# A three-block graph network on one core: weights loaded in earlier stages, 128-partition loads, and work moved between engines in the graph attention

## The chip, the core and the metric

The kernel runs on one core of one Trainium2 chip. The core has four compute engines, each with an instruction queue of its own: TensorE (PE, matrix products and transposes), VectorE (DVE), ScalarE (ACT) and GpSimd (POOL). A fifth queue, SyncE (SP), issues most of the transfers between HBM and on-chip memory. Each engine works through its queue in program order; order between engines is made by semaphores, numbers that one engine raises and another waits for. The metric is device time of one execution in microseconds; lower is better.

## The reference

The input is 1,250 nodes with 512 features, 20,000 edges (`src`, `dst`). Four blocks follow each other, each applied to a layernormed `x` and added to `x`:

```
x = x + sage(layernorm(x), src, dst)              # mean over the edges' sources, two 512x512 products, layernorm
x = x + ffn(layernorm(x))                         # attention, layernorm, 8 experts
x = x + gat(layernorm(x), src, dst)               # 8 heads
x = x + last(layernorm(x))                        # 7 small products, rounding

# ffn: 8 heads of 64
o = softmax(q @ k.T / 8) @ v @ Wo + bo
h = layernorm(x + o) * ln1_g + ln1_b
probs = softmax(h @ gate_W + gate_b)              # the expert with the largest share gets the node
out = max(probs) * (gelu(h @ W1[e] + b1[e]) @ W2[e] + b2[e])

# gat, for each head, an edge from s to t:
Wx = x @ Ws + Wb
score = leaky_relu(Wx[t] @ a_w[:64] + Wx[s] @ a_w[64:] + a_b, 0.2)
out[t] = sum over edges of softmax(score over the edges into t) * Wx[s]
```

## The kernel before

The program is a row of stages, each with a block of code for every engine; a stage begins when all engines have ended the one before. Nodes lie in T = 10 tiles of P = 125 rows; the 512 features make C = 4 blocks of 128. `QUADS` groups the tiles as 4, 4 and 2.

`index_edges`, `count_edges` and `sage` turn the edges into a matrix that counts the edges between each pair of nodes, and compute the first block. Logarithms of the counts go to HBM as `log_rows`, 1,250 x 1,250; no edge becomes a very low number.

`attention` runs 40 steps (4 pairs of heads by 10 tiles of queries). PE makes scores, transposes the probabilities in five groups and multiplies them by the values; ScalarE and VectorE share the copies out of PSUM. The output is `keep.o`.

`routing` transposes `keep.o`, multiplies by Wo (`project`, L1041), and lets VectorE add the residual and normalise tile by tile: statistics, then subtract and scale (`rstd` comes from GpSimd), then two more instructions for `ln1_g` and `ln1_b` (L1120, L1121). Its weights are loaded by SyncE at the stage's start, on the semaphore `w_in`; GpSimd adds the bias `bo` to `keep.y` there. PE then transposes the normalised tiles by groups (`turn`) and multiplies by the gate's weights (`gate`). Tokens are sorted by expert into slots of 128 rows.

`experts` loops over pairs of experts, PE doing up and down products slot by slot; SyncE loads weights one expert ahead into two buffers.

`gat_inputs` loads the weights of the graph attention, gathers the experts' outputs (`got`, indirect DMAs from GpSimd, one for each tile), adds them, and normalises. VectorE first folds the vectors `a_w` into the weights (`w_a`, L1506): eight multiplications and eight reductions. After VectorE has normalised all tiles of a group, PE transposes them (`turn_rows`) and, when all are turned, multiplies by `w_a`: the two halves of each edge's score for each node. These go to HBM as `halves` and, times 0.2, as `fifths`.

`gat` runs N = 40 steps: i is a pair of heads, t a tile of 125 target nodes, n = 10 i + t. SyncE broadcasts the pair's rows of `halves` and `fifths` to 125 partitions (`load_src`, L1584) and loads `logs`, 125 x 1,250, four steps ahead. For each head VectorE adds the tile's own half and takes the larger of the two rows, which is the leaky relu (`leaky`, L1746); then subtracts from the logs and finds the row's extreme (`shifted`, L1753). ScalarE takes exponentials with the row's total (`weight`). PE transposes them (`turn_head` and `turn_tail`, into `gat_heads` and `gat_tail`), ScalarE and VectorE copy, PE multiplies by the source nodes' values (`mix`, L1695) and turns the result back (`turn_back`). VectorE's `finish` takes the maximum of total and 1e-30 (L1760), the reciprocal (L1762), and adds the scaled result to `keep.res` (L1767). The values of the next pair of heads are made during the present one, one tile a step (`products`, L1704): five matmuls, of which one is the bias against a row of ones (L1709); ScalarE copies them from PSUM to `w_now` four tiles at a time (`values`, L1629), which frees the one bank `gat_product` for the next four. The order of all this is written out by hand, in a loop over s with n = s for VectorE's four long instructions, s - 1 for the exponentials, s - 2 for the transposes, s - 3 for `mix` and s - 4 for `finish`:

```
for s in range(2, N + 4):
    if s < N + 2:
        turn_head(s - 2, 0)
    if 3 <= s < N + 3:
        mix(s - 3, 0, 5)
    if s >= 4:
        turn_back(s - 4)
```

`last_mlp` is the fourth block. The functions that the change touches follow.

## Time and profile before

| what | value |
|---|---|
| median of 3 runs | 1915.87 us (1915.05 to 1917.85) |
| profiled execution | 1916.15 us in all, span 1914.4 us, mean granted clock 0.936 |
| busy | PE 87%, DVE 48%, ACT 32%, POOL 4% |
| transfers | 149.60 MB, 78 GB/s on average |

The profile is of one execution, from its first to its last instruction (the span). The stages can be told by the names of their tiles: counting and the first block to 373 us, attention to 791, routing to 893, experts to 1422, the inputs of the graph attention to 1489, the graph attention to 1809, the last block to 1914. In the timeline each line gives the start of a run of equal instructions, how long the run lasts, and the engine, line and tiles; brackets at the end give idle time before it and what ended that. In the windows, each engine's busy time stands with its number of instructions, followed by the granted clock (1.00 is 2.4 GHz, 0.50 is 1.2 GHz), the mean busy share of the 16 DMA engines and the rate.

### The profile page before, as it was taken

The numbers are of one execution on the slowest core, as the hardware profiler recorded it, in microseconds if no ns is written. First come the engines' busy times: TensorE is split into PE (matmuls) and PEld (weight loads), VectorE is DVE, ScalarE is ACT, GpSimd is POOL, SyncE is SP. The second block draws the span as 40 slices with busy tenths as digits, with TensorE's granted clock in tenths as the row PEclk, the third lists the DMA queues.
The fourth block names the chain that finished last, engine by engine and source line by source line (L and its number), as shares of the span: only waits on it lengthen the run. The fifth ranks groups of instructions, "written<-read, shape, count | busy, mean of one in ns | idle before, by whom it ended". The sixth has DMA issues, their size and how long they took to land. (4 is left out here: it accounts for less than half of the span.)

```text
span 1914.4 us, 27122 instructions
## 1 busy us (share of the span) xinstructions
PE 1672.2 (87%) x9341; PEld 1060.6 (55%) x9342; DVE 918.8 (48%) x1850; ACT 603.2 (32%) x1126; POOL 80.8 (4%) x102
## 2 busy tenths in 40 slices
PE   0897999799999999793999999999953869999788
PEld 0565444447676767561444444444422758888645
DVE  3999536625464646372111111111106468999651
ACT  0222321115453545310201101011101357788631
POOL 0000001000000000222000000000020000000020
PEclk9998999899999999885999999999985589999978
DMA  6000120100000000314543247330031333332010
GB/s 198 6 2 17 74 111 1 37 13 1 12 1 12 2 1 1 139 78 156 205 192 115 108 160 274 154 115 11 17 69 29 115 131 136 132 131 104 11 50 4
DMA packets 80339, 149.60 MB, mean 78 GB/s; under 512 B 28481, under 2 KB 36825, under 8 KB 76153
## 3 DMA queue, kind: packets, MB, share of 16 engines
q1 hardware_dynamic: 70729, 134.04, 19.3%
q10 hardware_dynamic: 5040, 9.18, 1.4%
q0 software_dynamic: 4480, 5.14, 1.2%
q8 instruction: 62, 1.02, 0.2%
q14 instruction: 28, 0.23, 0.0%
HBM read 127.45 MB, written 20.87 MB: 77 GB/s over the span
## 5 line engine op out<-in xcount | busy, mean ns | idle before, releaser
L1271 PE MATMUL up<-w,y 128*128 x544 | 239.8, 599 | 6.1 <-issue 4.5
L1294 PE MATMUL down<-w,o 128*128 x544 | 238.1, 596 | 3.2 <-ACT o L1332 3.2
L1332 ACT ACTIVATE o<-hid_turned,b_now 128x128 f32<-128x128 f32 x272 | 72.2, 416 | 414.3 <-PE hid_turned L1281 414.2
L1271 PEld LDWEIGHTS up<-w,y 128*128 128x128 f32 x544 | 102.7, 191 | 133.3 <-issue 133.3
L1294 PEld LDWEIGHTS down<-w,o 128*128 128x128 f32 x544 | 102.6, 191 | 126.5 <-issue 126.5
L303 PE MATMUL sums<-hot_src,hot_dst 128*125 128x512 bf16 (+1 forms) x600 | 113.5, 345 | 53.0 <-DVE hot_src L286 53.0
L1370 DVE COPY y<-up 128x512 f32<-128x512 f32 x68 | 47.1, 692 | 223.6 <-PE up L1271 223.6
L877 DVE TENSOR_SCALAR_CACHE_REDUCE probs<-scores 125x1250 f32<-125x1250 f32 x80 | 113.6, 1457 | 73.8 <-PE scores L746 73.8
L1695 PE MATMUL gat_mixed<-y,w_now 125*64 125x125 f32 x1600 | 104.8, 277 | 30.0 <-DVE res L1767 29.1
L1746 DVE SCALAR_TENSOR_TENSOR units<-src_halves,own_halves 125x1250 f32<-125x1250 f32 x80 | 117.9, 1516 | 24.8 <-DMA src_halves<-fifths_rows 23.3
L1753 DVE CUSTOM_DVE_ANT_0 units<-units,logs 125x1250 f32<-125x1250 f32 x80 | 113.5, 1457 | 27.5 <-DMA logs<-log_rows 27.5
L303 PEld LDWEIGHTS sums<-hot_src,hot_dst 128*125 128x125 bf16 x600 | 76.1, 138 | 90.3 <-issue 61.8
L764 PE MATMUL turned<-ident,probs 125*125 125x125 f32 x800 | 119.0, 287 | 1.6 <-DVE vals L884 0.9
L836 ACT ACTIVATE probs_t<-turned 125x500 f32<-125x500 f32 x120 | 66.3, 587 | 164.8 <-PE turned L764 164.7
L1382 DVE TENSOR_TENSOR y<-down,o 128x512 f32<-128x512 f32 x17 | 11.8, 692 | 221.2 <-PE down L1294 221.2
L286 DVE TENSOR_SCALAR hot_src<-node_no,edge_ends 128x1250 bf16<-128x1250 int16 x200 | 117.7, 593 | 0.0
L1612 ACT ACTIVATE units<-units,gat_least 125x1250 f32<-125x1250 f32 x80 | 106.8, 1335 | 19.4 <-DVE gat_least L1753 19.4
L764 PEld LDWEIGHTS turned<-ident,probs 125*125 125x125 f32 x800 | 96.3, 188 | 27.2 <-issue 26.3
L1695 PEld LDWEIGHTS gat_mixed<-y,w_now 125*64 125x64 f32 x1600 | 86.1, 138 | 40.2 <-issue 32.5
L841 ACT ACTIVATE probs<-probs,neg_max 125x1250 f32<-125x1250 f32 x80 | 106.1, 1335 | 2.1 <-DVE probs L877 2.1
L777 PE MATMUL mixed<-probs_t,vals 125*64 125x125 f32 x1600 | 102.9, 274 | 0.8 <-DVE o L906 0.8
L746 PE MATMUL scores<-k_t,q_t 64*125 64x512 f32 x480 | 94.8, 527 | 0.0
(292 smaller groups left out, 2207.5 us busy)
## 6 DMA issues: line engine op xcount, KB each, us to landing
w<-in_L_ffn_W SPq DMA_DIRECT2D x16, 4096.0 KB, 15.0
logs<-log_rows SPq DMA_DIRECT2D x40, 610.4 KB
log_rows<-log_part SPq DMA_DIRECT2D x10, 610.4 KB
src_halves<-halves_rows SPq DMA_DIRECT2D x8, 610.4 KB
src_halves<-fifths_rows SPq DMA_DIRECT2D x8, 610.4 KB
slots_in<-zeros SPq DMA_DIRECT2D x1, 4608.0 KB, 26.4
y<-slots_in ACTq DMA_DIRECT2D x18, 256.0 KB, 2.8
slots_out<-y ACTq DMA_DIRECT2D x17, 256.0 KB, 2.1
```

Source lines behind the costliest of these rows:

```text
L286: v.tensor_scalar(hot_src[:, CHUNKS * u + c], keep.node_no[:, 0:NODES], at[:, 0:1], None, ALU.is_equal).then_inc(hot_ok, 1)
L303: ins = pe.matmul(to[:, c0:c0 + w], hot_dst[:, CHUNKS * u + c], hot_src[:, CHUNKS * u + c, c0:c0 + w], start=False, stop=True, skip_group_ ...
L764: ins = pe.transpose(to[:, P * x:P * x + P], probs[:, m % 2, h, P * s:P * s + P], keep.ident[0:P, 0:P])
L777: ins = pe.matmul(mixed[rows, 0:P], vals[:, s, 2 * i + h], probs_t[:, m % 2, s, h], start=(s == 0), stop=(s == T - 1), tile_position=(0, H ...
L841: act.activation(probs[:, n % 2, h], probs[:, n % 2, h], ACT.Exp, bias=shift[:, n % 2, h:h + 1], scale=-1.0, accum_out=total[:, k:k + 1]). ...
L877: v.tensor_scalar(probs[:, n % 2, h], row_of(h), -S, 3e38, ALU.mult, ALU.min, accum_out=shift[:, n % 2, h:h + 1]).then_inc(shift_ok, 1)
L1271: ins = pe.matmul(up[:, f % 2], rows_t[:, c], w[:, c, 512 * f:512 * f + 512], start=(c == 0), stop=(c == C - 1))
L1294: ins = pe.matmul(down[:], hid_t[:, f], w[:, f], start=(f == 0), stop=(f == FB - 1))
L1612: act.activation(units[:, n % DEPTH, h], units[:, n % DEPTH, h], ACT.Exp, bias=least[:, n % DEPTH, h:h + 1], scale=-1.0, accum_out=total[: ...
L1695: ins = pe.matmul(mixed[rows, n % 2, 0:P], w_now[:, i % 2, s, rows], weight_t[:, n % 2, s, h], start=(s == 0), stop=(s == T - 1), tile_pos ...
L1746: v.scalar_tensor_tensor(units[:, n % DEPTH, h], src[:, i % 2, h, 0], own[:, t, 2 * i + h:2 * i + h + 1], src[:, i % 2, h, 1], ALU.add, AL ...
L1753: v.tensor_tensor_reduce(out=units[:, n % DEPTH, h], in0=units[:, n % DEPTH, h], in1=logs[:, n % AHEAD], scale=-1.0, scalar=-LOWEST, op0=A ...
```

## The change

Attention: SyncE also loads what routing needs (`ln_rows`, `gate_w`, `gate_b`) and, when the values are made, Wo into the tile that held Wv (`w_vo`) and bo into the one that held bv; GpSimd adds bo there. Ten semaphores of the transposes become three.

Routing: no loads of its own for these, no bias, two VectorE instructions in place of three for scale and shift; PE alternates gates and turns.

Experts: SyncE loads the graph attention's weights (`w_s` in the end of tile `o`, `a_w` in `w_vo`) ahead of the loop over experts; VectorE makes `w_a` and the bias of the halves after its loop, ahead of the last addition.

`gat_inputs`: SyncE loads the first four log tiles and the value bias, broadcast to 125 partitions. ScalarE normalises, x times rstd plus `below`, where `below` is minus mean times rstd, from GpSimd. PE transposes a group and multiplies it by `w_a` before it goes to the next group.

`gat`: sources are broadcast to 128 partitions, each head with a semaphore of its own; log loads move 128 rows, but for the last tile. The values are copied by VectorE, which adds their bias in the same instruction; the bias matmul is gone. Maximum and reciprocal (as a power of -1) are GpSimd's, into buffers four deep. PE transposes both heads and the tail, turns back, and then does the whole `mix`.

```diff
@@ attention
+                for k, n in enumerate(("ln1_g", "ln1_b")):
+                    sp.dma_start(keep.ln_rows[:, k], a["L0_ffn_" + n].unsqueeze(0).to_broadcast([P, D])).then_inc(keep.route_in, 16)
...
+                sp.wait_ge(vals_ok, T)
+                sp.dma_start(bv[:], a["L0_ffn_bo"].unsqueeze(0).to_broadcast([P, D])).then_inc(v_in, 16)
+                sp.dma_start(keep.w_vo[:], a["L0_ffn_Wo"].rearrange("(c p) n -> p c n", p=128)).then_inc(keep.route_in, 16)
...
+                for t in range(T):
+                    pool.tensor_tensor(keep.y[:, t], keep.y[:, t], bv[:], ALU.add)
...
-                        for g in range(GROUPED):
-                            pe.wait_ge(copied[g], m + 1)
+                        pe.wait_ge(*copied(m, 3))
+                        pe.wait_ge(*copied(m, 4))
@@ routing
-                pe.wait_ge(w_in, 96)
+                pe.wait_ge(w_in, 80)
...
                 gate(0)
                 turn(1)
+                gate(1)
                 turn(2)
-                gate(1)
                 gate(2)
...
-                        link(v.tensor_scalar(y, y, mv[:, t - 1, 0:1], rstd[:, t - 1:t], ALU.subtract, ALU.mult))
-                        link(v.tensor_tensor(y, y, rows[:, 1], ALU.mult))
-                        v.tensor_tensor(y, y, rows[:, 2], ALU.add).then_inc(t_ok, 1)
+                        link(v.scalar_tensor_tensor(y, y, mv[:, t - 1, 0:1], rows[:, 0], ALU.subtract, ALU.mult))
+                        v.scalar_tensor_tensor(y, y, rstd[:, t - 1:t], rows[:, 1], ALU.mult, ALU.add).then_inc(t_ok, 1)
@@ experts
                 load_w2(1, 1)
+                for c in range(C):
+                    sp.dma_start(w_s[:, c], a["L1_gnn_Ws"][:, 128 * c:128 * c + 128, :].rearrange("h p e -> p h e")).then_inc(gat_w_in, 16)
...
+                v.wait_ge(gat_w_in, 16 * (C + 6))
+                for c in range(C):
+                    for k in range(2):
+                        link(v.tensor_tensor(prod, w_s[:, c], a_w[:, :, k], ALU.mult))
+                        link(v.tensor_reduce(w_a[:, c, HEADS * k:HEADS * k + HEADS], prod, AX.X, ALU.add))
...
                 finish(SLOTS - 1, (SLOTS - 1) % 2, SLOTS // 2 + 1)
@@ gat_inputs
+                for n in range(AHEAD):
+                    load_logs(keep, sp, n)
...
-                    for t in tiles:
-                        ins = v.tensor_scalar(keep.y[:, t], keep.res[:, t], mv[:, t, 0:1], rstd[:, t:t + 1], ALU.subtract, ALU.mult)
...
+                        act.activation(keep.y[:, t], keep.res[:, t], ACT.Identity, bias=below[:, t:t + 1], scale=rstd[:, t:t + 1]
+                                       ).then_inc(y2_ok, 1)
...
+def load_logs(keep, sp, n):
+
+    t = n % T
+    rows = 128 if t < T - 1 else P
+    sp.dma_start(keep.logs[0:rows, n % AHEAD], keep.log_rows[P * t:P * t + rows, :]).then_inc(keep.logs_in[n % AHEAD], 16)
@@ gat
-                            sp.dma_start(src[:, i % 2, h, k], rows[row:row + 1, :].to_broadcast([P, NODES])).then_inc(src_in[i % 2], 16)
+                            sp.dma_start(src[:, i % 2, h, k], rows[row:row + 1, :].to_broadcast([128, NODES])).then_inc(src_in[i % 2][h], 16)
...
+            def _(pool):
+                pool.memset(minus_one[:], -1.0).then_inc(minus_ok, 1)
+                pool.wait_ge(minus_ok, 1)
+                for n in range(N):
+                    k = (2 * n) % KEPT
+                    pool.wait_ge(weight_ok, 2 * n + 2)
+                    if n >= 4:
+
+                        pool.wait_ge(added, n - 3)
+                    pool.tensor_scalar(some[:, n % 4], total[:, k:k + 2], 1e-30, None, ALU.max).then_inc(some_ok, 1)
+                    pool.wait_ge(some_ok, n + 1)
+                    pool.tensor_tensor(share[:, n % 4], some[:, n % 4], minus_one[:], ALU.pow).then_inc(share_ok, 1)
...
+                def values(i, g):
+
+                    t0, w = QUADS[g]
+                    v.wait_ge(product_ok, 3 * i + g + 1)
...
+                    v.tensor_tensor(w_now[:, i % 2, t0:t0 + w], product[0:P, 0:128 * w].rearrange("p (t e) -> p t e", t=w), bias,
+                                    ALU.add).then_inc(w_now_ok, 1)
...
-                    v.tensor_scalar(share[:, n % 2], total[:, k:k + 2], 1e-30, None, ALU.max).then_inc(share_ok, 1)
-                    v.wait_ge(share_ok, 2 * n + 1)
-                    v.reciprocal(share[:, n % 2], share[:, n % 2]).then_inc(share_ok, 1)
-                    v.wait_ge(share_ok, 2 * n + 2)
+                    v.wait_ge(share_ok, n + 1)
...
+                    if s == 0:
+                        for g in range(3):
+                            values(0, g)
+                    if 2 <= s:
+                        i, t = divmod(s - 2, T)
+                        if i + 1 < PAIRS and t in (3, 7, 9):
+                            values(i + 1, t // 4)
```

PE's row in the routing, before, from the transposes of `o` to the last gate product (`route_banks` are PSUM banks, `gate_w` the gate's weights, `t_t` the turned tiles):

```order
L590 MATMUL route_banks<-ident,o 128x125 x40
L1045 MATMUL route_banks<-w_o,o_t 125x512 x32
L590 MATMUL route_banks<-ident,y 128x125 x16
L1045 MATMUL route_banks<-w_o,o_t 125x512 x8
L1059 MATMUL route_banks<-gate_w,t_t 125x8 x16
L590 MATMUL route_banks<-ident,y 128x125 x24
L1059 MATMUL route_banks<-gate_w,t_t 125x8 x24
```

and PE's row in the same place of the changed kernel:

```order
L591 MATMUL route_banks<-ident,o 128x125 x40
L1055 MATMUL route_banks<-w_vo,o_t 125x512 x32
L591 MATMUL route_banks<-ident,y 128x125 x16
L1055 MATMUL route_banks<-w_vo,o_t 125x512 x8
L1069 MATMUL route_banks<-gate_w,t_t 125x8 x16
L591 MATMUL route_banks<-ident,y 128x125 x16
L1069 MATMUL route_banks<-gate_w,t_t 125x8 x16
L591 MATMUL route_banks<-ident,y 128x125 x8
L1069 MATMUL route_banks<-gate_w,t_t 125x8 x8
```

The second group's 16 gate products have moved ahead of the last group's eight transposes.

VectorE's row in one steady step of the graph attention, before:

```order
L1746 SCALAR_TENSOR_TENSOR units<-src_halves,own_halves 125x1250 x2
L1753 ISA units,gat_least<-units,logs 125x1250
L1753 ISA gat_least 125x1
L1753 ISA units,gat_least<-units,logs 125x1250
L1753 ISA gat_least 125x1
L1760 TENSOR_SCALAR gat_share<-gat_total 125x2
L1762 RECIPROCAL gat_share<-gat_share 125x2
L1767 SCALAR_TENSOR_TENSOR res<-gat_mixed,gat_share,res 125x64 x2
```

and its first step in the changed kernel, up to the second:

```order
L1780 SCALAR_TENSOR_TENSOR units<-src_halves,own_halves 125x1250 x2
L1787 ISA units,gat_least<-units,logs 125x1250
L1787 ISA gat_least 125x1
L1787 ISA units,gat_least<-units,logs 125x1250
L1787 ISA gat_least 125x1
L1798 TENSOR_TENSOR w_now<-gat_product,w_b 125x512 x2
L1798 TENSOR_TENSOR w_now<-gat_product,w_b 125x256
L1780 SCALAR_TENSOR_TENSOR units<-src_halves,own_halves 125x1250 x2
```

The three copies of the values (L1798), ScalarE's before, stand between the first step's long instructions and the second's; maximum and reciprocal have left the queue, and a later step ends with its two additions.

PE's row in one steady step of the graph attention, before (`w_s` are the values' weights):

```order
L1709 MATMUL gat_product<-w_b,ones 125x128
L1712 MATMUL gat_product<-w_s,y_t 125x128 x4
L1669 MATMUL gat_heads<-ident,units 125x125 x8
L1695 MATMUL gat_mixed<-y,w_now 64x125 x10
L1702 MATMUL gat_mixed<-ident,gat_mean_t 125x128
L1669 MATMUL gat_heads<-ident,units 125x125 x8
L1695 MATMUL gat_mixed<-y,w_now 64x125 x10
L1679 MATMUL gat_tail<-ident,units 125x125 x4
```

and in the changed kernel, where the weights `w_s` lie in tile `o`:

```order
L1736 MATMUL gat_product<-o,y_t 125x128 x4
L1695 MATMUL gat_heads<-ident,units 125x125 x16
L1705 MATMUL gat_tail<-ident,units 125x125 x4
L1728 MATMUL gat_mixed<-ident,gat_mean_t 125x128
L1721 MATMUL gat_mixed<-y,w_now 64x125 x20
```

The bias matmul is gone, and all transposes stand ahead of the twenty products, which stood in two halves between them.

## Rows read from the trace of the kernel before

**Rows 1.** Timeline, routing: start us, us, engine, line, operation, tiles [idle before <-releaser].

```profile
791.89 5.03 ACT L601 ACTIVATE o_t<-route_banks 128x500 f32<-128x500 f32 x12 [4.95 <-PE route_banks L590]
...
804.28 30.39 PE L1045 MATMUL route_banks<-w_o,o_t 128*125 128x512 f32 x64 [8.59 <-DMA gate_b<-in_L_ffn_gate_b]
...
834.04 0.69 DVE L1110 TENSOR_TENSOR y<-route_banks,y 125x512 f32<-125x512 f32 x1
...
836.21 7.03 PE L1045 MATMUL route_banks<-w_o,o_t 128*125 128x512 f32 x16
...
837.80 0.69 DVE L1110 TENSOR_TENSOR y<-route_banks,y 125x512 f32<-125x512 f32 x1
...
852.83 10.09 PE L1059 MATMUL route_banks<-gate_w,t_t 128*125 128x8 f32 x48
```

**Rows 2.** Timeline, experts to graph inputs; last, a DMA issue: count, median us to landing.

```profile
1418.59 0.69 DVE L1382 TENSOR_TENSOR y<-down,o 128x512 f32<-128x512 f32 x1 [19.98 <-PE down L1294]
...
1436.30 1.21 POOL L1461 DMA_INDIRECT units<-slots_out,place  x1 [0.30 <-issue]
...
1437.12 0.69 DVE L1506 TENSOR_TENSOR prod<-w_s,a_w 128x512 f32<-128x512 f32 x1 [17.83 <-DMA w_b<-in_L_gnn_Wb]
...
1449.25 2.72 DVE L1516 SCALAR_TENSOR_TENSOR res<-units,gate,res 125x512 f32<-125x512 f32 x4
...
1469.97 0.17 DVE L1524 TENSOR_SCALAR gat_var<-gat_mv 125x2 f32<-125x2 f32 x1
...
1474.60 10.56 PE L1475 MATMUL gat_banks<-y_t,w_a 128*16 128x500 f32 x24 [0.66 <-issue]
...
units<-slots_out,place POOLq DMA_INDIRECT x10, 9.2
```

**Rows 3.** Timeline, start of the graph attention; last, a wait: total, times, longest us.

```profile
1490.39 19.11 SPq L1599 DMA_DIRECT2D logs<-log_rows  x4
...
1495.11 2.07 PE L1712 MATMUL gat_product<-w_s,y_t 128*125 128x128 f32 x8
...
1510.59 2.95 DVE L1746 SCALAR_TENSOR_TENSOR units<-src_halves,own_halves 125x1250 f32<-125x1250 f32 x2 [23.34 <-DMA src_halves<-fifths_rows]
...
1518.18 2.95 DVE L1746 SCALAR_TENSOR_TENSOR units<-src_halves,own_halves 125x1250 f32<-125x1250 f32 x2
...
DVE units L1753 <- DMA logs<-log_rows: 27.5, 4, 16.6
```

**Rows 4.** Windows: us, length, PE PEld DVE ACT POOL busy, granted clock, DMA share, GB/s.

```profile
806.00:812.00 6.00, 6.00 (x11) 2.52 (x10) 1.09 (x2) 0.00 (x0) 6.00 (x6) 0.70 1.01 430
...
1500.00:1510.00 10.00, 9.43 (x34) 7.85 (x35) 0.00 (x0) 0.52 (x1) 0.00 (x0) 0.50 0.32 131
```

**Rows 5.** Timeline of the graph attention in steady state, VectorE and PE.

```profile
1641.50 0.17 DVE L1760 TENSOR_SCALAR gat_share<-gat_total 125x2 f32<-125x2 f32 x1
...
1641.90 0.48 DVE L1767 SCALAR_TENSOR_TENSOR res<-gat_mixed,gat_share,res 125x64 f32<-125x64 f32 x2
...
1642.30 2.94 DVE L1746 SCALAR_TENSOR_TENSOR units<-src_halves,own_halves 125x1250 f32<-125x1250 f32 x2
...
1647.13 0.48 PE L1709 MATMUL gat_product<-w_b,ones 1*125 1x128 f32 x2
...
1648.71 2.94 DVE L1746 SCALAR_TENSOR_TENSOR units<-src_halves,own_halves 125x1250 f32<-125x1250 f32 x2
...
1653.73 0.48 PE L1709 MATMUL gat_product<-w_b,ones 1*125 1x128 f32 x2
```

**Rows 6.** Timeline, GpSimd beside VectorE in the routing and the last network.

```profile
821.04 0.78 POOL L355 TENSOR_TENSOR route_rstd<-route_var,minus_half 125x1 f32<-125x1 f32 x1 [3.34 <-DVE route_var L1114]
...
821.45 0.69 DVE L1120 TENSOR_TENSOR y<-y,route_rows 125x512 f32<-125x512 f32 x1
...
1826.53 10.98 POOL L1899 TENSOR_TENSOR res<-res,y 125x5120 f32<-125x5120 f32 x1 [8.22 <-DVE feats L2037]
...
1826.69 10.84 DVE L2042 TENSOR_TENSOR mask<-asked 125x10 f32<-125x10 f32 x1
```

More of the change, by code:

```diff
@@ L1022, in _ @@
                                    pattern=[[1, P]], channel_multiplier=-1).then_inc(const_ok, 1)
-                pool.wait_ge(w_in, 96)
-                for t in range(T):
-                    pool.tensor_tensor(keep.y[:, t], keep.y[:, t], rows[:, 0], ALU.add).then_inc(bo_ok, 1)
                 for t in range(T):
@@ L1642, in copy_mean @@
                     act.activation(mean_t[:, n % 2], mixed[:, n % 2, 0:P], ACT.Copy).then_inc(mean_t_ok, 1)
-                for g in range(3):
-                    values(0, g)
                 for s in range(1, N + 4):
@@ L1708, in products @@
                         pe.wait_ge(w_now_ok, 3 * i + g)
-                    pe.matmul(product[0:P, 128 * x:128 * x + 128], keep.ones[0:1, 0:P], keep.w_b[0:1, 128 * i:128 * i + 128],
-                              start=True, stop=False)
                     for c in range(C):
```

238 lines of the change are left out of this document (125 added, 113 removed).

## The prediction

> **What bounds the kernel now.** I read the page's busy shares first (PE 87%), but an average over stages with different limits prices nothing, so I went through the timeline at the stage borders that the change touches. Five stages follow each other: graph counting and the first layer (to 373 us), attention (373 to 791), routing (791 to 893), experts (893 to 1422), the inputs of the graph attention (1422 to 1489) and the graph attention itself (1489 to 1809), then the last network. Only four readings matter.
>
> Routing begins with a wait of its own making: ScalarE has copied the turned attention output by 796.92 (791.89 + 5.03), yet the projection starts at 804.28, after 8.59 us of idle PE that ended with the last of six loads issued at the stage's start [rows 1]. VectorE then sets the pace, 3.76 us a tile (834.04 to 837.80), while PE does two tiles in 7.03 us [rows 1].
>
> The inputs stage is a chain on VectorE. It waits 17.83 us for the weight loads, spends 1437.12 to 1449.25 folding attention vectors into the weights (w_a), then works through three groups of tiles; the last group's variance is ready at 1469.97, and PE's w_a products end at 1485.16 (1474.60 + 10.56) [rows 2].
>
> The graph attention starts on transfers. SyncE hands out four log loads in 19.11 us, 4.78 each, and VectorE's first instruction waits 23.34 us for the sources [rows 3]. With 125-partition loads the DMA engines are busy 0.32 of the time at 131 GB/s; with the 128-partition expert weights it was 1.01 and 430 GB/s [rows 4]. VectorE later waits four times, 27.5 us in all, for logs [rows 3].
>
> In steady state two engines are nearly level: VectorE's own work takes 6.41 us a tile (1642.30 to 1648.71), PE's queue 6.60 (1647.13 to 1653.73) [rows 5].
>
> **The change, part by part**, against the profiled execution (span 1914.4 us, 1916.15 us in all; the median shown is 1915.87).
>
> Attention. Semaphores are merged, so PE waits fewer times, and GpSimd adds the bias bo to ten tiles. PE is never short of work there, and VectorE's instructions read PSUM. Nothing: 0, with 3 us either way for what the merged waits may cost or give.
>
> Routing. The loads are gone, the bias too; PE starts at about 797.2 instead of 804.28. It had started at a low granted clock (0.70 on average in 806 to 812, [rows 4]); now the idle time before it is 1.5 us, so it should stay at 2.4 GHz. VectorE's three 512-column instructions after the statistics become two: one of 0.69 [rows 6] goes, the fused ones are a little longer, so I take 0.47 off 3.76 and get 3.29; PE then bounds at 7.03 / 2 = 3.5 a tile. Ten tiles and the first turn: 797.2 + 35 + 2 = 834. Then gate 0 (3.5), turn 1 with its copies (3.7), gate 1, turn 2, gate 2. Gates 1 and 2 took 10.09 us together [rows 1], at the low clock; I keep that, add 2.3 for the turn and copies between them, and end at 853.5 where 862.9 stood: -9.5. If the gates run at 2.4 GHz it is -15, if the new order adds waits for ScalarE's copies -8.
>
> Experts. SyncE issues the moved weight loads behind the second expert's weights, and the third expert's are not due until the first two are done. The w_a work (12.13 us, [rows 2]) moves into VectorE's queue ahead of the last addition, where 19.98 us of waiting for PE stand [rows 2]. Hidden: 0; without that cover it would cost up to 12.
>
> Inputs. The weight loads and w_a leave VectorE's chain; what is late next is the gather. The tenth gather is issued at 1436.30, landing takes 9.2 us [rows 2], ten are issued 1.51 apart, so the fourth lands at about 1436.4 and the tenth at 1445.5. VectorE needs about 6.0 us for a group of four tiles without the normalising (2.72 for the four fused additions, [rows 2], nearly as much for the statistics, 0.7 for small ones), so variances are ready at 1442.4, 1448.4 and 1451.9, 18 us ahead of 1469.97. But the normalising becomes a relay: GpSimd takes two steps, ScalarE normalises a group in some 2 us, PE turns it, ScalarE copies, and the w_a products of a group stand in PE's queue ahead of the next turn. These 10.56 us were at the end, now they are interleaved, and PE starts them after a long idle stretch at the low clock. The last product then ends at 1465 (clock back up after the first group) to 1474 (low throughout), for 1485.16: -20 to -11. I take -16.5, nearer the first, since PE came back up inside these very products before.
>
> Graph attention, start. Let S = 1488.9, when the source loads go out. On all engines a load should take 4.78 x 0.32 = 1.5 us. The first head's sources would be there at S + 5.5, the logs long before, for 1510.59 = S + 21.7. But the copies of the products (call them values) move from ScalarE to VectorE, behind the first tile's four long instructions and ahead of the second tile. PE makes a product in 2.07 us at the low clock [rows 3]; four are ready by then, the other six must be made while VectorE stands: first tile done at S + 12.8, values at 13.5, then 4 products and their copy to 22.5, 2 more to 27.4. The second tile starts there; it started at 1518.18 = S + 29.3 [rows 3]. So 16 us of faster loading gives 1.9.
>
> Graph attention, the rest. Of the 27.5 us of waiting for logs, 1.88 lay before the second tile; the other 25.6 go, since a load of 1.5 us four tiles ahead cannot be late. VectorE loses the maximum and the reciprocal, 0.40 us a tile (1641.50 to 1641.90, [rows 5]): 39 x 0.40 = 15.6. It gains nine values (for each of three head pairs two of 512 columns at 0.69 and one of 256 at about 0.4, 1.8 with gaps): 5.5. PE loses the bias matmul, 0.41 of 6.60, and so comes to 6.19, level with VectorE's 6.01 + 0.18. For two engines so close I allow 1.6 of mutual waiting. Sum: -1.9 - 25.6 - 15.6 + 5.5 + 1.6 = -36, from -28 to -41.
>
> GpSimd takes over the two small steps, 80 instructions, and no row shows GpSimd between back-to-back VectorE instructions with two SBUF inputs. From below: 0, as in routing, where a GpSimd power of 0.78 us ran across a VectorE multiplication with two SBUF inputs that still took 0.69 [rows 6]. From above: VectorE stands through both, 2 x 0.78 = 1.56 a tile, 62 us. I take 0, the nearer row in size, and keep the other end.
> That other end is the rule of the Trainium skill in "SBUF — State Buffer", section "SBUF: two separate sides": VectorE and GpSimd share a pair of ports as an exclusive lock, held for the whole instruction, also against VectorE instructions with two SBUF inputs. The trace agrees for a long GpSimd instruction: a 125x10 VectorE multiplication took 10.84 us while GpSimd added for 10.98 [rows 6]; by the small one it is open. By the rule the sum loses most of its gain.
>
> Sum: -9.5 - 16.5 - 36 = -62; 1916.15 - 62 = 1854.
>
> **The rivals.**
> A. GpSimd is kept out by VectorE's long instructions and its results come late, or VectorE stands for part of each: half of the upper bound, 0.78 a tile, 31 us: 1885. For it: VectorE holds two-input instructions for over 5.6 of 6 us, and the long case in rows 6. Against it: four tiles pass between a sum and its use, and the short case in rows 6.
> B. Slower than before: the same lock, but GpSimd gets in only when VectorE stands at its wait for the share, so that each tile pays the whole chain: 1.56 and hand-overs, which I take as 0.4, 1.96 x 40 = 78: 1932. It decides from 62 / 40 = 1.55 us a tile on. The slack of four tiles speaks against it.
> C. The wide loads do not spread. Sources and logs then still take 4.78 us each, the second head's sources arrive at S + 21.6 and the values push the second tile to about S + 40, 11 us later than now; the log waits partly stay, with four loads already done. Graph attention gives about 23 instead of 36: 1867. Against it: 0.32 and 1.01 in rows 4 differ in the partition count first of all; but the wide rows there are 8 KB pieces, these 5 KB.
>
> **How the numbers follow.** Forecast 0.67, A 0.20, B 0.04, C 0.09. The likeliest gives 1854; its own range, from the parts' ends taken together with luck in some, 1838 to 1870. The range takes in C and A up to 1886; B and the worst of A stay out. Faster by over 0.2% (3.8 us, about what a measurement of this kernel can tell): forecast, A and C, and a little is left for errors: 0.94; within it 0.02 (between A and B); slower 0.04.
>
> **What would show it.** Right: PE's projection starts about 1.5 us after the turns at the full clock; VectorE's first source wait in the graph attention falls to a third, its log waits vanish, and a new wait for products stands in the first tile; the steady tile takes 6.0 to 6.3 us; DMA share near 1 during source loads. Wrong: VectorE's long instructions at more than 1.46 and 1.52 us, or waits on GpSimd's share in every tile (A, B); DMA share of 0.32 in the graph attention (C); PE's projection still late, or w_a on the path before the last expert addition. The inputs stage is the least certain: if its last product ends after 1474 less the shift of routing, the relay was mis-sized.

## The result, and the profile after

The changed kernel takes 1844.76 us (median of 4 runs, 1842.1 to 1848.92); the kernel before took 1915.61 beside it. The ratio is 0.9626, 95% interval 0.9615 to 0.9638. The forecast was 1854, from 1838 to 1886. The direction was right and the time lies inside the range, near its fast end: a gain of 62 us was worked out, 71 came, and several terms of the sum were wrong. The profiled execution has a span of 1843.3 us for 1914.4.

Both spans can be cut at the same five events. First the timeline of the kernel before, at the events whose rows do not stand above:

```profile
791.23 4.46 PE L590 MATMUL route_banks<-ident,o 125*128 125x125 f32 x40 [0.91 <-PEq L689]
...
862.96 0.17 DVE L1125 TENSOR_TENSOR logits<-route_banks,gate_b 125x16 f32<-125x16 f32 x1 [3.17 <-PE route_banks L1059]
...
1488.94 0.26 SPq L1591 DMA_DIRECT2D src_halves<-halves_rows  x1
...
1809.21 6.03 DVE L2015 BATCH_NORM_STATS2 m_stats<-res 125x6 f32<-125x512 f32 x10 [0.32 <-PEq L1578]
```

and of the changed kernel, with the start of PE's projection and the last addition of the experts:

```profile
794.24 4.46 PE L591 MATMUL route_banks<-ident,o 125*128 125x125 f32 x40 [0.91 <-PEq L697]
...
800.17 27.70 PE L1055 MATMUL route_banks<-w_vo,o_t 128*125 128x512 f32 x64 [1.47 <-issue]
...
853.40 0.17 DVE L1133 TENSOR_TENSOR logits<-route_banks,gate_b 125x16 f32<-125x16 f32 x1 [5.71 <-PE route_banks L1069]
...
1409.49 0.69 DVE L1405 TENSOR_TENSOR y<-down,o 128x512 f32<-128x512 f32 x1 [7.86 <-PE down L1317]
...
1465.03 0.35 SPq L1629 DMA_DIRECT2D src_halves<-halves_rows  x1
...
1738.24 6.03 DVE L2062 BATCH_NORM_STATS2 m_stats<-res 125x6 f32<-125x512 f32 x10 [0.31 <-PEq L1616]
```

| stretch | before | after | difference | forecast |
|---|---|---|---|---|
| to the routing's first transposes | 791.2 | 794.2 | +3.0 | 0 |
| routing, to the last logits | 71.7 | 59.2 | -12.6 | -9.5 |
| experts, to the last addition | 555.6 | 556.1 | +0.5 | 0 |
| inputs, to the first source load | 70.4 | 55.5 | -14.8 | -16.5 |
| graph attention, to the last block's statistics | 320.3 | 273.2 | -47.1 | -36 |
| last block | 105.2 | 105.1 | -0.1 | 0 |

The differences are taken before rounding.

The first +3.0 is not the change's: 1.8 us of it lie ahead of the attention, in code that was not touched, and the rest in the attention, whose first transposes took 7.2 us here, at a granted clock of 0.50, and 5.9 before. In the executions of the same attention below in which they took some 6 us, the attention lasted 417.9 to 418.2 us; before it was 418.0. An execution of the attention of before (the kernel before with wide loads, below) had them at 7.3 us and lasted 419.4.

The inputs stage in the timeline of the changed kernel:

```profile
1412.68 1.92 SPq L1570 DMA_DIRECT2D logs<-log_rows  x4
...
1434.15 2.74 DVE L1548 SCALAR_TENSOR_TENSOR res<-units,gate,res 125x512 f32<-125x512 f32 x4 [23.97 <-DMA units<-slots_out,place]
...
1448.95 0.16 DVE L1557 TENSOR_SCALAR gat_var<-gat_mv 125x2 f32<-125x2 f32 x1
...
1459.19 1.99 PE L1505 MATMUL gat_banks<-y_t,w_a 128*16 128x250 f32 x8 [0.35 <-ACT y_t L1529]
```

The first group of gathered tiles is added 24.7 us after the experts' last addition (1434.15 - 1409.49). SyncE's first work in the stage, at 1412.68 and so 0.9 us before GpSimd's first gather (1413.55), is the four moved log loads; the load of the value bias follows them at 1414.64. The relay of GpSimd, ScalarE and PE behind the last variance takes 12.2 us (1448.95 to 1461.18), with a granted clock of 0.97 (1448 to 1465).

The start of the graph attention:

```profile
1465.08 5.40 PE L1736 MATMUL gat_product<-o,y_t 128*125 128x128 f32 x32 [2.08 <-PEq L1464]
...
1471.80 1.52 DVE L1780 SCALAR_TENSOR_TENSOR units<-src_halves,own_halves 125x1250 f32<-125x1250 f32 x1 [8.52 <-DMA src_halves<-fifths_rows]
1475.10 1.52 DVE L1780 SCALAR_TENSOR_TENSOR units<-src_halves,own_halves 125x1250 f32<-125x1250 f32 x1 [1.78 <-DMA src_halves<-fifths_rows]
...
1485.30 0.69 DVE L1798 TENSOR_TENSOR w_now<-gat_product,w_b 125x512 f32<-125x512 f32 x1 [5.31 <-PE gat_product L1736]
1488.09 0.42 DVE L1798 TENSOR_TENSOR w_now<-gat_product,w_b 125x256 f32<-125x256 f32 x1 [2.10 <-PE gat_product L1736]
1488.43 2.94 DVE L1780 SCALAR_TENSOR_TENSOR units<-src_halves,own_halves 125x1250 f32<-125x1250 f32 x2
```

The source wait of 23.34 us [rows 3] has become 8.52 and 1.78, and two new waits for products stand in VectorE's queue, 7.4 us together. With S the issue of the first source load (1465.03), the second tile starts at S + 23.4, for S + 29.2 before. The windows show the DMA engines in the source loads (1472 to 1476), where the kernel before had 0.32 and 131 GB/s [rows 4]:

```profile
1472.00:1476.00 4.00, 0.00 (x0) 0.00 (x0) 2.22 (x2) 0.00 (x0) 0.00 (x0) 0.60 1.01 379
```

And one steady step, VectorE and GpSimd, with GpSimd's two instructions after VectorE's last tile at the end:

```profile
1566.51 0.49 DVE L1807 SCALAR_TENSOR_TENSOR res<-gat_mixed,gat_share,res 125x64 f32<-125x64 f32 x2
...
1566.90 2.96 DVE L1780 SCALAR_TENSOR_TENSOR units<-src_halves,own_halves 125x1250 f32<-125x1250 f32 x2
...
1569.05 2.25 POOL L1766 TENSOR_SCALAR gat_some<-gat_total 125x2 f32<-125x2 f32 x1 [1.88 <-ACT units L1652]
...
1569.76 1.47 DVE L1787 CUSTOM_DVE_ANT_0 units<-units,logs 125x1250 f32<-125x1250 f32 x1
...
1571.14 1.47 DVE L1787 CUSTOM_DVE_ANT_0 units<-units,logs 125x1250 f32<-125x1250 f32 x1
...
1571.39 1.79 POOL L1768 TENSOR_TENSOR gat_share<-gat_some,minus_one 125x2 f32<-125x2 f32 x1
...
1572.91 2.96 DVE L1780 SCALAR_TENSOR_TENSOR units<-src_halves,own_halves 125x1250 f32<-125x1250 f32 x2
...
1728.33 0.21 POOL L1766 TENSOR_SCALAR gat_some<-gat_total 125x2 f32<-125x2 f32 x1 [1.88 <-ACT units L1652]
1728.62 0.70 POOL L1768 TENSOR_TENSOR gat_share<-gat_some,minus_one 125x2 f32<-125x2 f32 x1
```

A step is 6.01 us (1566.90 to 1572.91) for 6.41 [rows 5], with no wait of VectorE in it; the log waits of 27.5 us [rows 3] are all gone. GpSimd's maximum, 0.21 us alone, lasts 2.25 beside VectorE, its power 1.79 for 0.70. In this step the maximum ends at 1571.30 and the power at 1573.18, 0.07 and 0.57 us behind the ends of VectorE's two instructions at L1787 (1571.23 and 1572.61). That fits an instruction that waits for the end of a long one and then takes its own short time.

### The profile page after: what moved, and what is told of

It reads as the page before. It is cut to its first block and busy times, and to the rows that moved or that the text cites. A ratio compares the mean times of both kernels' runs of the same rounds, so it can differ in the third digit from the quotient of the medians.

```text
span 1843.3 us, 26947 instructions
## 1 busy us (share of the span) xinstructions
PE 1617.5 (88%) x9261; PEld 1029.3 (56%) x9262; DVE 902.0 (49%) x1765; ACT 598.5 (32%) x1124; POOL 239.8 (13%) x186
## 5 line engine op out<-in xcount | busy, mean ns | idle before, releaser
L1393 DVE COPY y<-up 128x512 f32<-128x512 f32 x68 | 47.1, 692 | 224.0 <-PE up L1294 224.0
L1780 DVE SCALAR_TENSOR_TENSOR units<-src_halves,own_halves 125x1250 f32<-125x1250 f32 x80 | 118.4, 1528 | 10.3 <-DMA src_halves<-fifths_rows 10.3
L1787 DVE CUSTOM_DVE_ANT_0 units<-units,logs 125x1250 f32<-125x1250 f32 x80 | 114.0, 1470 | 0.0
L1721 PE MATMUL gat_mixed<-y,w_now 125*64 125x125 f32 x1600 | 94.4, 271 | 21.6 <-DVE res L1807 17.2
L1766 POOL TENSOR_SCALAR gat_some<-gat_total 125x2 f32<-125x2 f32 x40 | 85.4, 2136 | 105.9 <-ACT units L1652 105.9
```

Source lines behind the costliest of these rows:

```text
L1721: ins = pe.matmul(mixed[rows, n % 2, 0:P], w_now[:, i % 2, s, rows], weight_t[:, n % 2, s, h], start=(s == 0), stop=(s == T - 1), tile_pos ...
L1780: v.scalar_tensor_tensor(units[:, n % DEPTH, h], src[0:P, i % 2, h, 0], own[:, t, 2 * i + h:2 * i + h + 1], src[0:P, i % 2, h, 1], ALU.add ...
L1787: v.tensor_tensor_reduce(out=units[:, n % DEPTH, h], in0=units[:, n % DEPTH, h], in1=logs[0:P, n % AHEAD], scale=-1.0, scalar=-LOWEST, op0 ...
```

## The experiments

Each kernel is the changed one with the edit shown, unless another base is named. Times are medians of 4 runs.

**Who pays for GpSimd.** Maximum and reciprocal back on VectorE:

```diff
-                    pool.tensor_scalar(some[:, n % 4], total[:, k:k + 2], 1e-30, None, ALU.max).then_inc(some_ok, 1)
...
-                    pool.tensor_tensor(share[:, n % 4], some[:, n % 4], minus_one[:], ALU.pow).then_inc(share_ok, 1)
...
+                    v.tensor_scalar(some[:, n % 4], total[:, k:k + 2], 1e-30, None, ALU.max).then_inc(some_ok, 1)
...
+                    v.reciprocal(share[:, n % 4], some[:, n % 4]).then_inc(share_ok, 1)
```

> The changed kernel (median 1844.76 us) with the maximum and the reciprocal of the graph attention back on VectorE, nothing on GpSimd. Theory 'GpSimd waits, VectorE pays nothing' (in the trace of the changed kernel the maximum takes 2.25 us and the power 1.79 beside VectorE, 0.21 and 0.70 after VectorE's last tile): two instructions of together 0.40 come back in each of the 35 steps up to the end of tile 39, +14.0 us, 1858.8; mean of L1780 and L1787 unchanged at 1528 and 1470 ns or down to before's 1516 and 1457. Theory 'VectorE pays for part of it': what it paid comes back; if it pays half of the contended 4.04 us, 2 us a tile, the kernel becomes faster, about 1780; if it pays only the 12 and 13 ns by which its long instructions differ, 1856.8.

Measured: 1859.56, +14.8; the graph attention is 288.0 us for 273.2. That is near the 14.0 of the theory in which VectorE pays nothing, and far from the gain that would show if VectorE paid half. A price of 12 ns an instruction (1856.8) is only 2.8 us away, so the next run has to settle it. It asks how much GpSimd can do there:

```diff
+                    pool.tensor_tensor(spare[:, x], some[:, n % 4], minus_one[:], ALU.pow).then_inc(spare_ok, 1)
```

> The changed kernel with one more GpSimd power in each step, behind the one that VectorE waits for, into a tile that nobody reads. Theory 'GpSimd gets in only where VectorE is not in a long instruction, and waits': two places a step were enough for two instructions; three need three, GpSimd falls behind by one place a step, its shares come late, and a step becomes as long as three places: up to 9.0 us a step for 6.01, up to +110. Rival 'its contended time is all that counts': 2.25 + 1.79 + 1.79 = 5.83 us, still under 6.01: no change, 1845. Rival 'VectorE lets it in and stands meanwhile': an uncontended power is 0.70, +28, 1873.

Measured: 1845.3, no change; the graph attention takes 273.3 us. So not only does VectorE pay nothing: GpSimd also gets in at more than two places a step, and the theory of two places falls. The groups by line of this kernel, GpSimd's three and VectorE's two long ones (busy us, mean ns):

```profile
L1768 POOL TENSOR_SCALAR gat_some<-gat_total 125x2 f32<-125x2 f32 x40 | 85.0, 2124 | 49.6 <-ACT units L1654 47.6
L1770 POOL TENSOR_TENSOR gat_share<-gat_some,minus_one 125x2 f32<-125x2 f32 x40 | 69.6, 1739 | 3.3
L1773 POOL TENSOR_TENSOR gat_spare<-gat_some,minus_one 125x2 f32<-125x2 f32 x40 | 58.3, 1456 | 0.0
...
L1785 DVE SCALAR_TENSOR_TENSOR units<-src_halves,own_halves 125x1250 f32<-125x1250 f32 x62 | 90.9, 1502 | 0.0
L1792 DVE CUSTOM_DVE_ANT_0 units<-units,logs 125x1250 f32<-125x1250 f32 x62 | 87.5, 1444 | 0.0
```

With more GpSimd work VectorE's long instructions are not longer (1502 and 1444 ns on average; 1528 and 1470 in the changed kernel): the 12 ns that the first expectation asked about, and that lie above the 1.46 and 1.52 us which the prediction had named as a sign of A or B, are no price of GpSimd's work.

**The width of the loads.** Sources and logs to 125 partitions again, the first four logs still loaded ahead:

```diff
-    rows = 128 if t < T - 1 else P
+    rows = P
...
-                            sp.dma_start(src[:, i % 2, h, k], rows[row:row + 1, :].to_broadcast([128, NODES])).then_inc(src_in[i % 2][h], 16)
+                            sp.dma_start(src[0:P, i % 2, h, k], rows[row:row + 1, :].to_broadcast([P, NODES])).then_inc(src_in[i % 2][h], 16)
```

> The changed kernel with sources and logs loaded to 125 partitions again; the first four logs stay loaded ahead. Theory 'the width does it': a load takes 4.78 us as before, the second head's sources come at about S + 21.5 (S is the first source load's issue) in place of S + 10.1, the second tile starts 11 to 12 us later, and the two later bursts of four source loads make the logs late again by 4.8 to 6.4 each: +20 to +25, about 1867. Theory 'loading four logs ahead did it': only the start is later, +11, 1856. Theory 'neither': 1845.

Measured: 1880.61, +35.9. VectorE's waits in the list of this kernel:

```profile
DVE res L1548 <- DMA units<-slots_out,place: 31.1, 2, 27.4
DVE units L1780 <- DMA src_halves<-fifths_rows: 21.9, 2, 13.8
DVE units L1787 <- DMA logs<-log_rows: 12.8, 2, 6.6
```

The graph attention is 25.2 us longer, what the theory of the width gives for it: loading ahead alone does not do it. The other 7.1 us that it had not foreseen lie in the inputs stage (62.6 us): the first group is added 28.1 us after the last addition, for 24.7, beside log loads that now last longer. The routing's gates account for most of the rest (3.1; see below).

The width alone, in the kernel before:

```diff
-                            sp.dma_start(src[:, i % 2, h, k], rows[row:row + 1, :].to_broadcast([P, NODES])).then_inc(src_in[i % 2], 16)
+                            sp.dma_start(src[:, i % 2, h, k], rows[row:row + 1, :].to_broadcast([128, NODES])).then_inc(src_in[i % 2], 16)
...
-                    sp.dma_start(logs[:, n % AHEAD], keep.log_rows[P * t:P * t + P, :]).then_inc(logs_in[n % AHEAD], 16)
+                    r = 128 if t < T - 1 else P
+                    sp.dma_start(logs[0:r, n % AHEAD], keep.log_rows[P * t:P * t + r, :]).then_inc(logs_in[n % AHEAD], 16)
```

> The kernel before with one part of the change alone: sources and logs loaded to 128 partitions. Theory 'the width does most of the graph attention's gain': the source wait of 23.3 us falls to some 8, the log waits of 27.5 us go, and since VectorE's and PE's queues stay as they were (6.41 and 6.60 us a tile), the gain is 14 + 25.6 less up to 7 where PE becomes the bound: 33 to 40, 1877 to 1884. Rival 'the gain needs the logs loaded ahead': the first logs come behind the sources and the log waits shrink only in part: 15 to 25, 1892 to 1902.

Measured: 1889.48 for 1917.78 beside it, ratio 0.9851 (0.9833 to 0.9869); the graph attention is 23.9 us shorter, less than expected. Its waits show where the rest went, and the window the DMA engines at its start:

```profile
DVE units L1747 <- PE gat_tail L1680: 12.6, 2, 9.7
...
DVE units L1747 <- DMA src_halves<-fifths_rows: 11.7, 1, 11.7
```

```profile
1490.00:1500.00 10.00, 9.31 (x35) 7.66 (x35) 1.99 (x2) 0.60 (x1) 0.00 (x0) 0.50 0.98 352
```

No log wait is left, and the wait for the sources falls from 23.34 to 11.7 us, but VectorE then waits 12.6 us for PE's transposes, which stand behind ten products at half the clock. The same loads were worth 25 us beside the change's other parts.

**The order on PE.** The steps of the kernel before (one head, half of the mixing, turning back, the other head, the other half, the tail):

```diff
-                        turn_head(s - 2, 1)
-                        turn_tail(s - 2)
+                    if 3 <= s < N + 3:
+                        mix(s - 3, 0, 5)
                     if s >= 4:
                         turn_back(s - 4)
...
```

> The changed kernel with PE's order in the graph attention as before (one head, half of the mixing, turning back, the other head, the other half, the tail). Theory 'the order bought the end': the stretch from the end of tile 39 to the next stage grows from 12.45 us to before's 15.88 and some small waits of VectorE come back, +3.4 to +6, 1848 to 1851. Rival 'the order keeps PE off the bound in every tile': PE is busy 55.6 of 60 us in the steady state, and two waits for ScalarE a tile in place of one cost 0.2 us a tile or more: +8 and more, 1853 or above. Rival 'nothing': 1845.

Measured: 1852.82, +8.1, but only 4.9 of it are in the graph attention; 3.1 are the routing's gates and 1.8 the inputs stage, which vary from run to run in code that this edit does not touch. Of the 4.9, the end (from VectorE's last tile to the last block) takes 3.0: 15.5 us for 12.45. There VectorE waits for one turned-back tile after the other, four times and 12.8 us in all (1.85, 4.72, 4.72, 1.49), where the changed kernel waits three times and 9.8 us (4.71, 2.56, 2.56). One of the waits of 4.72, and one of the changed kernel's of 2.56:

```profile
1738.68 0.47 DVE L1811 SCALAR_TENSOR_TENSOR res<-gat_mixed,gat_share,res 125x64 f32<-125x64 f32 x2 [4.72 <-PE gat_mixed L1728]
```

```profile
1734.41 0.48 DVE L1807 SCALAR_TENSOR_TENSOR res<-gat_mixed,gat_share,res 125x64 f32<-125x64 f32 x2 [2.56 <-PE gat_mixed L1728]
```

**What delays the gathers.** The four log loads behind them, and with these the load of the value bias (250 KB), which stands next in SyncE's queue:

```diff
+                for q, (t0, n) in enumerate(QUADS):
+                    sp.wait_ge(got_in[q], 16 * n)
                 for n in range(AHEAD):
                     load_logs(keep, sp, n)
```

> The changed kernel with the first four log loads issued only when all ten gathers have landed. Theory 'the log loads delay the gathers': the first group's addition, 24.7 us after the last expert addition now, comes at some 18 to 19 us, and with it the whole inputs stage: -6, 1839. Rival 'the gathers take that long by themselves': no change, 1845. Rival 'the logs then collide with the sources': the first tile waits for logs, -6 at the inputs and up to +3 at the start of the graph attention, 1842.

Measured: 1833.53, -11.2; the inputs stage takes 44.9 us for 55.5. The timeline:

```profile
1407.82 0.69 DVE L1405 TENSOR_TENSOR y<-down,o 128x512 f32<-128x512 f32 x1 [7.86 <-PE down L1317]
...
1421.81 2.75 DVE L1550 SCALAR_TENSOR_TENSOR res<-units,gate,res 125x512 f32<-125x512 f32 x4 [13.30 <-DMA units<-slots_out,place]
...
1431.48 1.95 SPq L1572 DMA_DIRECT2D logs<-log_rows  x4
```

The first group is added 14.0 us after the last addition, not 24.7. The median time of a gather from issue to landing is 4.4 us, for 10.8 in the changed kernel and 9.2 in the kernel before [rows 2], where weight loads run beside the gathers. So the theory's 18 to 19, taken from before's times, was too late. The windows of the gathers, first of the changed kernel, then of this one, show the DMA engines nearly full with the other loads and less than half busy without:

```profile
1412.00:1434.00 22.00, 0.00 (x0) 0.00 (x0) 0.00 (x0) 0.00 (x0) 12.14 (x10) 0.50 0.95 230
```

```profile
1411.00:1422.00 11.00, 0.00 (x0) 0.00 (x0) 0.19 (x1) 0.00 (x0) 8.31 (x7) 0.50 0.43 110
```

What the logs and what the bias load cost by itself was not measured. Nothing collides later: the graph attention takes 273.6 us.

**The wait for products.** The first pair's values behind the first, second and third tile:

```diff
-                    if s == 0:
-                        for g in range(3):
-                            values(0, g)
+                    if s < 3:
+                        values(0, s)
```

> The changed kernel with the first pair's three copies of values behind VectorE's first, second and third tile in place of all three behind the first. Theory 'VectorE stands in its own queue for PE's products': its two waits there, 5.31 and 2.10 us, go, and since VectorE sets the pace of the rest, the kernel gains 7.4: 1837.4. Rival 'PE is late instead': the products' second and third group now wait for VectorE's tiles, the first transposes start later, and VectorE's fourth tile waits for them: half or less is left, 1841 to 1845.

Measured: 1836.43, -8.3; the graph attention is 6.4 us shorter and of the two waits, 7.4 us, 0.8 are left, as the first theory says. This edit and the one before it, and the second pair's sources one step later:

```diff
-                    if t == AHEAD - 1:
+                    if t == AHEAD:
                         if n // T + 1 < PAIRS:
                             load_src(n // T + 1)
```

> The changed kernel with the log loads behind the gathers (11 us faster by itself, 1833.5), the values spread over the first three tiles, and the second pair's sources loaded one step later, so that they don't share the DMA engines with the first pair's. Theory 'each removes a wait of its own': -11.2, -7.4, and the first two waits for sources (8.52 and 1.78 us) shrink by 2 to 3 together: 1823 to 1825. Rival 'they stand in for each other' (the later start of PE's transposes takes back what the sources give): 1826 to 1833.

Measured: 1827.83, in the rival's range, but not for its reason: the graph attention takes 266.4 us, as short as with the spread values alone (266.8). The third edit did nothing: VectorE's waits for sources are 8.64 and 1.59 us, for 8.52 and 1.78, so the second pair's loads had not slowed the first pair's. The kernel misses the sum of the other two, 1825.2, by 2.6 us, about what the routing took more in it (62.2 us for 59.2).

**The order of turns and gates.** The routing's order of before:

```diff
                 turn(1)
+                turn(2)
                 gate(1)
-                turn(2)
                 gate(2)
```

> The changed kernel with PE's order in the routing as before: turn 1, turn 2, gate 1, gate 2. Theory 'the alternation fills PE's wait for the last tile': undone, gate 1's 4.89 us no longer lie in that wait, +2 to +3, 1847. Rival 'it is worth nothing': the last tile is normalised at 841.2, turn 2 and both gates (10.09 us in the trace of before) end at 853.4 all the same, 1844.8. The stretch to read is from the routing's first transposes to the last logits, 59.2 us now.

Measured: 1841.13, -3.6. The times of the two kernels overlap (1840.38 to 1845.04 here), so the stage decides: it is 2.1 us shorter, both theories fall, and the alternation costs. In the eight profiles with it, the routing takes 59.1 to 62.2 us; in the four without, 57.0 to 57.2. PE's timeline, first of the changed kernel, then of this one:

```profile
842.58 4.89 PE L1069 MATMUL route_banks<-gate_w,t_t 128*125 128x8 f32 x32 [0.98 <-ACTq L1106]
...
849.84 3.53 PE L1069 MATMUL route_banks<-gate_w,t_t 128*125 128x8 f32 x16 [0.61 <-ACTq L1106]
```

```profile
842.93 7.29 PE L1069 MATMUL route_banks<-gate_w,t_t 128*125 128x8 f32 x48
```

Alternating, PE stands for ScalarE's copies ahead of each gate, and the two gates take 8.4 us; together, behind both turns, 7.3 without a pause. PE's granted clock makes the spread of the eight: gate 2 took 3.53 us in all of them (0.50 in the changed kernel, 849.8 to 853.4), and gate 1 took 6.89 us in the four in which the stage took 62.2, 4.2 to 4.9 in the others. Gate 0, of as many matmuls as gate 1, took 3.56 at the full clock.

**A version that beats both, and PE's clock.** The edits that helped by themselves, together:

```diff
                 turn(1)
+                turn(2)
                 gate(1)
-                turn(2)
                 gate(2)
...
+                for q, (t0, n) in enumerate(QUADS):
+                    sp.wait_ge(got_in[q], 16 * n)
...
-                    if s == 0:
-                        for g in range(3):
-                            values(0, g)
+                    if s < 3:
+                        values(0, s)
```

> The changed kernel with the three edits that helped by themselves: logs behind the gathers, values spread over the first three tiles, and PE's order in the routing as before. If they add up: 1844.8 - 11.2 - 8.3 - 3.6 = 1821.7, or 1824 if the routing's order gives only the 2.1 us that its stage shows. If PE's clock in the gates, and not their order, made the routing's difference, 1825 to 1828.

Measured: 1823.08 (1822.64 to 1824.14), ratio to the kernel before 0.9508 (0.9492 to 0.9524). The edits add up, in the stages too: routing 57.1, inputs 44.9, graph attention 266.8 us. In this kernel, the values were then put back on ScalarE and their bias on PE, in place of the spreading:

```diff
+                    act.activation(w_now[:, i % 2, t0:t0 + w], product[0:P, 0:128 * w].rearrange("p (t e) -> p t e", t=w), ACT.Copy
+                                   ).then_inc(w_now_ok, 1)
...
+                    pe.matmul(product[0:P, 128 * x:128 * x + 128], keep.ones[0:1, 0:P], keep.w_b[0:1, 2 * i:2 * i + 2].rearrange("p h e -> p (h e)"),
+                              start=True, stop=False)
```

> Logs behind the gathers and the old order of the gates as in the kernel with the three edits, and the copies of the values back on ScalarE with the bias matmul back on PE. Theory 'VectorE sets the pace and PE has room': VectorE loses nine copies of 4.6 us together and three at the start, 1.7, and the start's wait: 5 to 7 us faster than the kernel with the three edits, 1815 to 1819. Rival 'PE has no room': it is busy 5.57 of 6.01 us a step, and 0.41 more in 30 steps makes it late: 0 to 8 us slower than the kernel with the three edits.

Measured: 1829.12, 6.0 slower than the kernel with the three edits; 3.8 of it are in the graph attention (270.6 us), 2.0 lie ahead of the routing. The rival named the side, but not the cause: a step is 6.01 us here too, so PE has room. What is lost in the graph attention stands at its start, a wait of VectorE for PE's transposes, and the window there shows PE busy nearly throughout and never above half its clock:

```profile
DVE units L1798 <- PE gat_tail L1721: 10.4, 1, 10.4
```

```profile
1452.00:1481.00 29.00, 27.32 (x100) 22.61 (x100) 17.05 (x18) 1.22 (x3) 0.10 (x1) 0.50 0.68 241
```

The last run puts only the bias back on PE; VectorE still copies, without adding:

```diff
+                    v.tensor_copy(w_now[:, i % 2, t0:t0 + w], product[0:P, 0:128 * w].rearrange("p (t e) -> p t e", t=w)).then_inc(w_now_ok, 1)
```

> The kernel with the three edits (1823.08 us), with the bias of the values back as a matmul of one row on PE, ahead of each product; VectorE copies without adding, so its queue stays the same. Theory 'the one-row matmuls between the products keep PE's granted clock at 0.50 at the start': the ten products take 2.07 + 0.7 each as in the trace of before (2.0 of before's ten tiles have 25.3 us of PE in 27), the first transposes end some 10 us later, and VectorE's fourth tile waits for them: +7 to +11, 1830 to 1834. Rival 'the clock rises there whatever is multiplied' (it was ScalarE's or the stage's timing): the bias costs 0.41 to 0.79 us each, hidden behind VectorE: 0 to +2, 1823 to 1825. Rival 'PE has no room for it in the steady state': 0.41 in each of 30 steps, +3 and more, spread over the steps and not at the fourth tile.

Measured: 1833.99, +10.9 over the kernel with the three edits; the graph attention is 10.6 us longer (277.4). A window of this kernel, two of the kernel with the three edits (its first four products, then the next six), and this one's waits:

```profile
1466.00:1482.00 16.00, 15.21 (x59) 12.88 (x59) 10.60 (x12) 1.43 (x2) 2.19 (x2) 0.50 0.19 66
```

```profile
1450.00:1457.00 7.00, 6.20 (x32) 6.04 (x32) 0.00 (x0) 1.28 (x1) 0.10 (x1) 0.63 0.84 258
1465.00:1474.00 9.00, 7.76 (x53) 7.57 (x54) 9.00 (x10) 2.67 (x4) 2.31 (x2) 0.79 0.46 151
```

```profile
DVE w_now L1801 <- PE gat_product L1740: 7.6, 2, 5.4
DVE units L1784 <- PE gat_tail L1707: 3.3, 1, 3.3
```

With a matmul of one row ahead of every product, the granted clock stays at 0.50 (in this kernel's first products too, 1452 to 1458) and a product with its bias takes some 2.7 us; without, the clock rises among the products. The size is the first theory's; the waits stand at the copies first and only then at the fourth tile. Later steps again take 6.01 us, so the third theory falls.

## Why the prediction came out as it did

Routing. The start went as worked out: PE's projection stands 5.93 us behind the first transposes, for 13.05, and at the full clock. VectorE's tile is 3.4 us for the forecast 3.5. Worked out to 19.5 us, turns and gates took 17.1. The prediction had priced the new order of turns and gates at 1.5 us at worst, and it is a loss of 2 to 5 us: with the old one the stage comes to -14.7.

Experts. Hidden, as forecast: w_a runs between PE's products, and VectorE's wait behind it shrank from 19.98 us [rows 2] to 7.86.

Inputs. The sum, -14.8 for -16.5, is inside its range because two errors met. The step that failed is the gather: the fourth was to land 17.8 us after the last addition, from before's landing times, and the group came after 24.7. The sum counted the log loads, which the change moves into this stage, at nothing, although they and the load of the value bias are in flight with the gathers; with both moved behind, the stage gains 25.5. The relay, in turn, was priced at 13 to 22 us behind the last variance, at some 17 in the sum, and took 12.2, with the clock up (0.97): the last variance came 6.2 us later behind the last addition than worked out, and the relay gave 4.6 of it back.

Graph attention. Here the forecast's own range, -28 to -41, did not hold the -47.1. Its terms, one by one: the start gave 5.8, not 1.9. The log waits gave the 25.6 forecast. Maximum and reciprocal gave 14.0, not 15.6, as the last four lie where VectorE waits anyway. The values cost 4.6, not 5.5. The 1.6 for mutual waiting did not come. The end gave 3.4 that the sum did not have. What remains, 2.8, are small waits of VectorE that went: between 1530 and 1720 the kernel before had 3.1 us of them, the changed kernel none.

The step that failed most is the start. It was right that the values would block VectorE, but they were priced with products at 2.07 us, read from the kernel before at half the clock [rows 3]. The last run shows that this clock belonged to the bias matmul, which the change takes out: four products take 5.4 and 5.2 us, not 8.3. The first tile ended later than worked out, S + 14.3 for S + 12.8, and took 1.5 us of that back. The end was missed because PE's new order was priced by its busy time in the steady state, not by how tiles follow each other when VectorE has no more to do; the old order costs 3.0 us there.

GpSimd. The value taken, 0, is right, and rivals A and B fall: VectorE never stands. The first half of A did occur, since GpSimd is kept out and its results come some 3 us late; four tiles of slack cover that. The exclusive lock of the Trainium skill's "SBUF — State Buffer", section "SBUF: two separate sides", says that whichever starts first blocks the other. The trace agrees: in [rows 6] VectorE stood for 10.84 us behind a long GpSimd instruction, and here GpSimd stands, 2.25 us for 0.21. The loss of most of the gain, which the prediction drew from the rule, did not come: VectorE's step stayed at 6.01 us with two and with three GpSimd instructions in it. Why the short ones, once they get in, do not hold VectorE, no run shows.

Rival C fell too: the source loads ran with a DMA share of 1.01. The Trainium skill, "DMA: Bandwidth & Descriptors", section "Why a DMA increments its semaphore by 16 and not by 1", gives the number of engines that a load uses as the largest up to 16 that divides the slowest dimension of both sides (sizes of 1 left out); worked out from it, that is 5 for 125 partitions and 16 for 128. The trace agrees, 5/16 being 0.31 for the 0.32 of [rows 4].

No run undid the moves of the weight loads and of w_a, the fused scale and shift, or the merged semaphores; what these gave is read from the waits that went.

## What to carry to other kernels

When transfers are moved to an earlier stage, look up which other transfers are in flight there and who waits for them: here 2.5 MB of logs and a bias of 250 KB, loads that nobody needed yet, held up the gathers by 10.7 us. When work leaves an engine, read anew the durations that were taken with that work in place, the clock among them. And a faster feed pays only as far as the next engine follows: the wide loads alone gave 24 us and a new wait of 12.6.

## What the runs showed of the hardware that was not expected

A matmul with one row between groups of 128-row products held PE at 1.2 GHz (0.50 granted) through a stretch of 29 us in which it was busy for 27.3; without it the clock rose within the first products. The runs show that the one-row matmuls decide it there, not why. In the steady state, with one of them in a step of 6.4 to 6.6 us, the clock of the kernel before was 1.00 (1620 to 1680).

Small GpSimd instructions beside VectorE's back-to-back instructions with two SBUF inputs grew by 1.1 and 2.0 us with two in a step, and by 0.8 to 1.9 on average with three; VectorE's step stayed at 6.01 us in both.
